# Half of each chunk's power tables added in SBUF before the matrix products of the token stage

## The diff under test

From chunk 1 on, P1 and P2 of half b go to three rotating buffers of their own. VectorE makes both, one chunk ahead; GpSimd then issues a transfer from SBUF to SBUF that adds P2 onto P1 (512 KB read, added to 512 KB), and TensorE waits for it and does two products for half b, not four. In chunks 1 to 3 GpSimd issues it behind G2 of half b, from chunk 4 on ahead of that. GpSimd makes P2 of half a (VectorE in chunk 1). Half a, and all of chunk 0, keep four products. Waits on TensorE go by halves. Five of the eleven pieces for the norms are loaded before the stage by one transfer; three are squared ahead of the first tables and two behind the second, and the rest go one to a chunk.

```diff
+        HQ, PB_AT = Q // 2, 528
+        PB1, PB2 = ([x[u][:, HQ:Q] for u in range(2)] + [cut(work, PB_AT + k * HQ, HQ)] for k, x in enumerate((P1, P2)))
+        EARLY_NORMS = 5
+        VECTOR_P2 = (1,)
...
+            def sum_b(n):                                      # GpSimd
+                pool.wait_ge(tok_v.sem, tok_v.at(f"P2_{n}b"))
+                pool.dma_start(PB1[n % 3], PB2[n % 3], accum_op=ALU.add).then_inc(s_sum[n % 3], 16)
+            g2(0, "a")
+            g2(0, "b")
+            for n in CHUNKS[1:]:
+                if n not in VECTOR_P2:
+                    p2(n)
+                g2(n, "a")
+                if n >= 4:
+                    sum_b(n)
+                g2(n, "b")
+                if n < 4:
+                    sum_b(n)
...
+            def powers_b(n):                                   # VectorE
+                if n >= 3:
+                    dve.wait_ge(tok_p.sem, tok_p.at(f"mm{n - 3}b"))
+                p1(n, "b", grid(PB1[n % 3]))
+                p2(n, "b", grid(PB2[n % 3]))
...
+            powers_b(1)
+            for n in CHUNKS[1:]:
+                if n >= 2:
+                    dve.wait_ge(tok_p.sem, tok_p.at(f"mm{n - 2}a"))
+                p1(n, "a", grid(P1[n % 2])[:, HALVES["a"]])
+                if n in VECTOR_P2:
+                    p2(n, "a", grid(P2[n % 2])[:, HALVES["a"]])
+                g1(n, "a")
+                if n + 1 < NCHUNK:
+                    powers_b(n + 1)
+                g1(n, "b")
...
+                    if n and x:                                # TensorE
+                        pe.wait_ge(s_sum[n % 3], summed(n))
+                    powers_of = [PB1[n % 3], PB2[n % 3]] if x else [P1[u][:, 0:HQ], P2[u][:, 0:HQ]]
+                    products = [(power, coeff[u][:, x * HQ:(x + 1) * HQ]) for power in (powers_of[:1] if n and x else powers_of) for coeff in (G1, G2)]
                     for hr in range(8):
-                        for k in range(4):
+                        for m, (power, coeff) in enumerate(products):
...
+            act.wait_ge(s_norms, 16)                           # ScalarE
+            for q in range(3):
+                square_norm(act, q)
             act.wait_ge(set_v.sem, set_v.at("mag_first"))
             tables(0)
```

More of the change, by code:

```diff
@@ L223, in build @@
         MAG_ZW = PS.rearrange("p b x -> p (b x)")[:, 0:2 * H * (AW - 1)].rearrange("p (g h a) -> p g h a", g=2, a=AW - 1)
-        RE_BANK, IM_BANK, WARM, WB_BANK = (7, 4), 6, 5, 3
+        RE_BANK, WI_BANK, WARM, WB_BANK = (7, 4), (6, 5), 2, 3
         AL, BE = PS[:, RE_BANK[0], 0:H], PS[:, RE_BANK[0], H:2 * H]
@@ L230, in build @@
         assert Q == HC * PW
+        HQ, PB_AT = Q // 2, 528
+        PB1, PB2 = ([x[u][:, HQ:Q] for u in range(2)] + [cut(work, PB_AT + k * HQ, HQ)] for k, x in enumerate((P1, P2)))
+        EARLY_NORMS = 5
+        NORM_IN = cut(big, Q, EARLY_NORMS, SP_COLS)
+        assert EARLY_NORMS * SP_COLS <= 2 * Q
         s_early, s_dt, s_w, s_c, s_late, s_par, s_rope, s_gate = (
@@ L270, in build, with summed @@
         CHUNKS = range(NCHUNK)
[L272 to L281, removed]
+        s_sum, s_norms = [sem(f"s_sum{r}") for r in range(3)], sem("s_norms")
+        VECTOR_P2 = (1,)
+        def summed(n):
+            return 16 * (n // 3 + (n % 3 > 0))
+        ahead_b = lambda n: [f"{x}_{n + 1}b" for x in ("P1", "P2")] if n + 1 < NCHUNK else []
+        tok_v = steps("tok_v", [f"{x}_0{k}" for k in "ab" for x in ("P1", "P2", "G1")] + ahead_b(0) + [
+            name for n in CHUNKS[1:] for name in [f"P1_{n}a"] + [f"P2_{n}a"] * (n in VECTOR_P2) + [f"G1_{n}a"] + ahead_b(n) + [f"G1_{n}b"]])
+        tok_g = steps("tok_g", ["G2_0a", "G2_0b"] + [
+            name for n in CHUNKS[1:] for name in [f"P2_{n}a"] * (n not in VECTOR_P2) + [f"G2_{n}a", f"G2_{n}b"]])
+        tok_t = steps("tok_t", [f"{x}_{n}" for n in CHUNKS for x in ("re", "wi", "im")])
         tok_e = steps("tok_e", [f"ev{n}{x}" for n in CHUNKS for x in "ab"])
@@ L307, in tok_sync @@
             sp.dma_start(gate_T[:], a["gate_T"]).then_inc(s_gate, 16)
+            sp.dma_start(NORM_IN.rearrange("p k x -> p (k x)"), a["shared"][:, 0:EARLY_NORMS * SP_COLS]).then_inc(s_norms, 16)
             halves = ((slice(0, HALF), slice(HALF, P)), (slice(HALF, P), slice(0, HALF)))
@@ L383, in tables @@
                 if n >= 2:
-                    act.wait_ge(tok_v.sem, tok_v.at(f"G1_{end_of(n - 2)}"))
+                    act.wait_ge(tok_v.sem, tok_v.at(f"G1_{n - 2}b"))
                 for half in range(2):
@@ L389, in tables @@
                     act.wait_ge(set_v.sem, set_v.at("mag"))
[L390 to L394, removed]
+                at = 0 if n == 0 or n in VECTOR_P2 else HC * 4
+                for half in range(2):
+                    last = act.activation(bank(WI_BANK[n % 2], half, 1)[:, :, at:], turned(ROT, n, 1, 1, 2)[:, :, at:], ACT.Copy, scale=(1.0, -1.0)[half])
+                last.then_inc(tok_t.now(f"wi_{n}"), 1)
+                groups = 1 if n == 0 or n in VECTOR_P2 else 2
                 for half in range(2):
                     last = act.activation(turned(IM_ZW, n, half, 0, groups), turned(ROT, n, 1, 0, groups), ACT.Copy, scale=(1.0, -1.0)[half])
-                last.then_inc(tok_t.now(("zi" if n % 2 == 0 else "im") + f"_{n}"), 1)
+                last.then_inc(tok_t.now(f"im_{n}"), 1)
+            act.wait_ge(s_norms, 16)
+            for q in range(3):
+                square_norm(act, q)
             act.wait_ge(set_v.sem, set_v.at("mag_first"))
@@ L403, in tok_scalar @@
             tables(1)
-            load_norm(act, 0)
-            load_norm(act, 1)
+            for q in (EARLY_NORMS, EARLY_NORMS + 1):
+                load_norm(act, q)
+            for q in range(3, EARLY_NORMS):
+                square_norm(act, q)
+            act.wait_ge(nm_square, EARLY_NORMS)
             for n in CHUNKS:
@@ L413, in tok_scalar @@
                         tok_e.now(f"ev{n}{'ab'[x]}"), 1)
-                for q in range(2 * n, min(2 * n + 2, MCH)):
-                    square_norm(act, q)
+                    if x == 0 and EARLY_NORMS + n < MCH:
+                        square_norm(act, EARLY_NORMS + n)
                 if n == NCHUNK - 3:
@@ L421, in tok_scalar, with norm_in @@
                     split(act, 1)
+        def norm_in(q):
+            return NORM_IN[:, q, :] if q < EARLY_NORMS else stage_of(q % 2)
         def load_norm(act, q):
-            if q >= 2:
+            if q >= EARLY_NORMS + 2:
                 act.wait_ge(nm_square, q - 1)
-            act.dma_start(stage_of(q % 2), a["shared"][:, q * SP_COLS:(q + 1) * SP_COLS]).then_inc(nm_load[q % 2], 16)
+            act.dma_start(norm_in(q), a["shared"][:, q * SP_COLS:(q + 1) * SP_COLS]).then_inc(nm_load[q % 2], 16)
         def square_norm(act, q):
-            act.wait_ge(nm_load[q % 2], 16 * (q // 2 + 1))
-            act.activation(stage_of(q % 2), stage_of(q % 2), ACT.Square, accum_out=NORM[:, q:q + 1]).then_inc(nm_square, 1)
-            if q + 2 < MCH:
+            if q >= EARLY_NORMS:
+                act.wait_ge(nm_load[q % 2], 16 * ((q - EARLY_NORMS) // 2 + 1))
+            act.activation(norm_in(q), norm_in(q), ACT.Square, accum_out=NORM[:, q:q + 1]).then_inc(nm_square, 1)
+            if EARLY_NORMS <= q < MCH - 2:
                 load_norm(act, q + 2)
@@ L454, in fast @@
             return by_8(x)[:, n * HC + h0:n * HC + h1, :].unsqueeze(2).broadcast_to([P, h1 - h0, 8, 8])
+        RANGE = {"a": (0, HC // 2), "b": (HC // 2, HC)}
+        HALVES = {k: slice(*r) for k, r in RANGE.items()}
         def tok_gpsimd(pool):
@@ L467, in tok_gpsimd, with part @@
                 pool.tensor_tensor(b1, b1, MAG_B[:, :, h0:h1].rearrange("p a h -> p h a"), ALU.mult).then_inc(set_g.now("mag2" + "ab"[x]), 1)
-            for n in CHUNKS:
-                u = n % 2
-                if n >= 2:
[L471 to L482, removed]
+            def part(x, n, k):
+                return grid(x[n % 2])[:, HALVES[k]]
@@ new lines, in p2, with g2 @@
+            def p2(n):
+                pool.wait_ge(tok_t.sem, tok_t.at(f"im_{n}"))
+                if n == 2:
+                    pool.wait_ge(s_b2[1], 32)
+                if n >= 2:
+                    pool.wait_ge(tok_p.sem, tok_p.at(f"mm{n - 2}a"))
+                pool.tensor_tensor(part(P2, n, "a"), slow(WI_, n, *RANGE["a"]), fast(B2, n, *RANGE["a"]), ALU.mult).then_inc(tok_g.now(f"P2_{n}a"), 1)
+            def g2(n, k):
+                pool.wait_ge(tok_t.sem, tok_t.at(f"im_{n}"))
+                if n % 2 == 0 and n <= 2 and k == "a":
+                    pool.wait_ge(s_v[n // 2], 32)
+                if n >= 2:
+                    pool.wait_ge(tok_p.sem, tok_p.at(f"mm{n - 2}{k}"))
+                pool.tensor_tensor(part(G2, n, k), slow(V, n, *RANGE[k]), fast(ZI, n, *RANGE[k]), ALU.mult).then_inc(tok_g.now(f"G2_{n}{k}"), 1)
@@ new lines, in tok_vector, with p1, p2 @@
+            to = [P, HC // 2, 8, 8]
+            def p1(n, k, out):
```

(45 more changed lines are left out.)

## The computation

```python
def _L0_tok_ref(C, log_dt, log_w_real, w_imag, L):      # H, N, L = 256, 64, 512
    dt = jnp.exp(log_dt)
    Cc = C[..., 0] + 1j * C[..., 1]
    w = -jnp.exp(log_w_real) + 1j * w_imag
    dtA = w * dt[:, None]
    K = dtA[:, :, None] * jnp.arange(L)
    Cm = Cc * (jnp.exp(dtA) - 1.0) / w
    K = jnp.einsum('chn,hnl->chl', Cm, jnp.exp(K))
    return 2 * K.real
```

## Where the time went without the edit

| what | value |
|---|---|
| time, median of 3 | 830.52 us (828.70 to 833.54) |
| the profiled execution | 835.92 us, span 834.1 us, mean granted clock 0.973 |
| TensorE busy | 758.9 us (91%) |
| VectorE busy | 489.1 us (59%) |
| GpSimd busy | 346.4 us (42%) |
| ScalarE busy | 310.3 us (37%) |
| line 662, first to last start on TensorE | 45.4 to 108.2 us |

### Its profile

One profiled execution on the slowest core, in us unless ns is written; L12 is line 12 of the kernel. 1 busy time (PEld: TensorE's weight loads), 2 busy tenths in 40 slices (PEclk: granted clock), 3 DMA queues, 4 the chain that ended last, 5 costly groups with the idle time before them and its releaser, 6 DMA issues.

```text
span 834.1 us, 19002 instructions
## 1 busy us (share of the span) xinstructions
PE 758.9 (91%) x6723; PEld 474.8 (57%) x6724; DVE 489.1 (59%) x922; ACT 310.3 (37%) x600; POOL 346.4 (42%) x362
## 2 busy tenths in 40 slices
PE   0099998989889999999999989999999999999985
PEld 0099996645455454564555535656656565666652
DVE  7987658387884766657954524554444444444442
ACT  6767425144224261544423403333232322323221
POOL 2278651151480030400067743545455554455433
PEclk9999997679999999999999999999999999999998
DMA  5342171035345051777353457978768777676753
GB/s 219 71 134 80 42 248 52 22 101 127 70 137 103 27 153 53 186 204 171 97 140 86 129 119 180 174 136 137 149 121 139 132 136 137 133 143 123 122 98 52
DMA packets 127534, 101.84 MB, mean 122 GB/s; under 512 B 96016, under 2 KB 96144, under 8 KB 126960
## 3 DMA queue, kind: packets, MB, share of 16 engines
q1 hardware_dynamic: 99984, 45.74, 23.8%
q0 software_dynamic: 14240, 30.06, 19.9%
q10 hardware_dynamic: 13248, 25.17, 10.8%
HBM read 48.46 MB, written 28.15 MB: 92 GB/s over the span
## 4 chain that ended last, share of the span: by engine, by line
PE 75%; DVE 9%; DMA 6%; POOL 4%; issue 3%; ACT 2%; SPq 0%; POOLq 0%; DVEq 0%; ACTq 0%
PE PS L2213 11%; PE PS L2215 11%; PE PS L2214 11%; PE PS L1159 9%; PE PS L1160 9%; PE PS L1161 9%; PE PS L662 6%; PE PS L819 3%; DMA out_dram<-work 2%; PE PS L2236 2%; PE PS L1376 1%; DVE big L1519 1%; DVE work L1524 1%; POOL big L482 1%; DMA big<-x_dram,work 1%
## 5 line engine op out<-in xcount | busy, mean ns | idle before, releaser
L2213 PE MATMUL PS<-big,work 128*128 x493 | 165.8, 336 | 5.0 <-DMA work<-big 2.7
L2214 PE MATMUL PS<-big,work 128*128 x493 | 165.7, 336 | 0.0
L2215 PE MATMUL PS<-big,work 128*128 x493 | 165.7, 336 | 0.0
L2385 POOL DMA_INDIRECT out_dram<-work x55 | 88.1, 1602 | 115.5 <-DMA out_dram<-work 62.3
L2278 ACT ACTIVATE work<-PS 128x768 f16<-128x768 f16 x55 | 44.6, 810 | 163.9 <-PE PS L2236 163.9
L2327 DVE SCALAR_TENSOR_TENSOR work<-work 128x352 f16<-128x352 f32 x55 | 32.2, 586 | 89.6 <-ACT work L2285 89.6
L1768 POOL DMA_INDIRECT slots_dram<-work x48 | 48.9, 1019 | 79.8 <-DVE work L2129 61.4
L2369 POOL DMA_INDIRECT big<-x_dram,work x55 | 55.3, 1005 | 46.3 <-POOL work L2366 46.3
L2213 PEld LDWEIGHTS PS<-big,work 128*128 128x128 f16 x493 | 48.5, 98 | 39.8 <-issue 6.2
L2215 PEld LDWEIGHTS PS<-big,work 128*128 128x128 f16 x493 | 48.4, 98 | 36.3
L2214 PEld LDWEIGHTS PS<-big,work 128*128 128x128 f16 x493 | 48.4, 98 | 33.6
(11 more groups left out here) (282 smaller groups left out, 1628.1 us busy)
## 6 DMA issues: line engine op xcount, KB each, us to landing
big<-in_weights ACTq DMA_DIRECT2D x33, 272.0 KB, 3.9
work<-in_weights ACTq DMA_DIRECT2D x31, 272.0 KB, 3.1
work<-in_shared ACTq DMA_DIRECT2D x28, 256.0 KB, 3.2
x_dram<-big SPq DMA_DIRECT2D x24, 256.0 KB, 2.3
out_dram<-big SPq DMA_DIRECT2D x24, 256.0 KB, 2.4
big<-big SPq DMA_DIRECT2D x4, 384.0 KB, 4.7
big<-in_par SPq DMA_DIRECT2D x1, 1185.0 KB, 10.5
big<-in_c_real SPq DMA_DIRECT2D x1, 1024.0 KB, 5.6
```

Source lines behind the costliest of these rows:

```text
L2213: pe.matmul(out, x_high, w_high, start=start, stop=False)
L2214: pe.matmul(out, x_high, w_low, start=False, stop=False)
L2215: return pe.matmul(out, x_low, w_high, start=False, stop=stop)
L2385: pool.indirect_dma_start(out_d, bass.IndirectOffsetOnAxis(ap=S_NUM[u][:, 0:1], axis=0), YO[u], None, compute_op=ALU.add).then_inc(s_add[u ...
```

## Measured

The edit saved 0.56% of the run time.

The changed kernel took 824.67 us (median of 20 runs, 818.92 to 838.09), the kernel before 828.10 us (20 runs) beside it. The ratio is 0.9944, with a 95% interval of 0.9919 to 0.9968: 4.6 us off, between 2.7 and 6.7 (828.1 times one less the ratio). Runs that were disturbed are left out of the ratio, which is why it says more than the 3.4 us between the medians. The profiled execution took 824.98 us, its span 823.2 us.

What follows compares the result with a forecast made beforehand. The prediction took TensorE to bound the token stage; 13.3 us of its work left out, less 3 to 6 us for GpSimd's pace and transfer waits, gave about 9 us off: 822 us, range 815 to 831.

Steps and rivals of the forecast that it cites:

- The work left out: Token stage, TensorE: halving half b's products in seven chunks takes 1.89 us off each, 13.3 us in all.
- GpSimd's pace and the wait for transfers: Token stage: GpSimd sets the pace at 6.5 us a chunk, half b waits on transfers; 3 to 6 us back.
- The sum: Token stage: 13.3 us less 3 to 6 us, a stage end near 99.5 us instead of 108.4.
- The rival of a slower kernel, by an adding transfer of 18 us: Token stage: adding transfer takes 18 us, three-buffer ring runs at 8.8 us a chunk, kernel 839 us; slower: chance 0.12.
- The early squares change nothing: Squares made early for the norms lie in ScalarE's idle time and change nothing.
- Everything behind the stage moves up with it: Behind the token stage: what follows is bound by TensorE and moves up with the stage's end, about 9 us off.

## Afterwards

### Why the prediction came out near the time, and by which wrong steps

What it said: 822 us, 815 to 831, from TensorE's work cut by 13.3 us, less 3 to 6 us for GpSimd's pace and for waiting on the transfers, with the stage ending near 99.5 us. The kernel took 824.67 us against 828.10, 4.6 us less by the ratio (2.7 to 6.7). The main cause of the outcome: 13.3 us of TensorE's work were left out, and the stage kept 6.1 of them, because TensorE ran out of instructions behind the adding transfers (4.9 us) and then ran for a while at the lower clock (1.7 us). The direction held and the time lies in the range, but partly by luck: the range holds the kernel before's 828.10 us as well, and 822 was counted from a first 830.52 us, 2.4 us above the later median. The gain was half of the 9 us forecast, and the step that was to give back 3 to 6 us named the wrong causes.

- **The work left out: right.** A chunk has 192 records of products in place of 256 and takes 5.77 us in place of 7.64. 448 records less at 7.58/256 us are 13.3 us.
- **GpSimd's pace and the wait for transfers, 3 to 6 us: wrong for this kernel.** The terms are sized well: GpSimd needs 6.7 us a chunk (6.5 forecast; one P2 ends at 75.77 us, the next at 82.43), and the adding transfers land in 6.1 us (6 to 8 estimated). But TensorE waited only 0.4 us for a transfer in the whole stage, and for GpSimd not at all: it was so late itself that GpSimd waited 1.2 us for it ahead of the last chunk's P2. With the transfers cut to 64 columns, and the same operations, issues and waits on GpSimd, TensorE was no longer late; then it waited 1.4 us for GpSimd at chunks 6 and 7 and 0.9 us for a transfer, and the stage ended at 96.9 us. So the forecast mechanism is real, comes to 2.3 us there, and is covered here by a larger one.
- **What took the gain, missing from the sum: TensorE ran out of instructions while the adding transfers filled the DMA engines.** It stood still for 5.4 us in five stops inside runs of products, where the program has no wait and the profile names no cause (it puts them down to "issue"); the kernel before has no such stop. 4.9 us of it, four stops, come after the first adding transfer has begun. At the longest, an adding transfer took 87.6% of the 16 engines from 78.9 to 82.1 us; no packet of the instruction queue started in that time, one did right behind it, and TensorE, out of work from 82.41 us, went on at 84.65 us. With the full transfers kept and the products not waiting for them, the stops were 5.6 us; with such transfers added to the kernel before, they rose from 0 to 5.6 us and its time from 828.02 to 835.44 us; with plain transfers, which fill the engines for half as long, they fell to 0.7 and 1.0 us in two traces; with transfers of 64 columns there were none. What lies inside the DMA engines, that is, why the fetch gets no turn, no record shows.
- **The clock, also missing.** Behind the 2.24 us stop the granted clock had a mean of 0.66 from 85 to 90 us, so 1.7 us were lost at 1.2 GHz. It happened again where the products did not wait for the transfers, with a longest stop of 2.1 us, and not in the stages whose stops were 1.5 us or shorter. No run varied the stop alone.
- **The sum, put right from the start of chunk 1.** That start comes 0.6 us earlier (54.11 us, not 54.67), as VectorE makes P2 of chunk 1 and TensorE no longer waits for GpSimd there. 13.3 and 0.6, less 5.0 of more idle time (4.9 of stops and 0.4 for a transfer, where there had been 0.3), 1.7 of clock, and some 0.8 that five interruptions cost beyond their rows (128 records between two of them take 3.95 us, 128 of 512 in a row 3.79), are 6.4 us; the stage ended 6.1 us earlier, at 102.3 us and not at 108.4.
- **The rival of a slower kernel, by an adding transfer of 18 us: it did not come.** The transfers landed in 5.7 to 6.1 us. (Its 26 us per three chunks are 8.7 us a chunk, not 8.8.)
- **The early squares change nothing: right.** They run in ScalarE's gap before the stage, and the first tables start at 38.27 us, 0.04 us later than before.
- **Everything behind the stage moves up with it: not settled.** 6.1 us lies inside the measured 2.7 to 6.7. A second trace of the kernel before had the stage's end at the same 108.5 us and a span 8.2 us shorter than the first, with a mean clock of 0.97 and not 0.77 from 125 to 200 us; single traces can't tell whether 1 or 2 us are given back there.

Of instruction fetching the Trainium skill ("Runtime: NRT & Kernel Launch", section Instruction fetch mechanics) says that each sequencer fetches 16 KiB blocks of 256 instructions through its own DMA queue while it executes, and that the cost of passing a block's end is mostly hidden. The kernel before agrees, with no stop inside a run over 16 such packets; the changed kernel, with 5.4 us of them over 12, shows where it stops being hidden. Of a reduce-scatter between cores, the Trainium skill ("Collectives: The Full Stack", section The bandwidth ceiling: the fold count and why AG ≠ RS ≠ AR) says that its reduce step isn't slowed by the arithmetic but by reading two sources, and comes to half of the rate of an all-gather, which copies. The size agrees here, with 6.1 us to landing against 3.1 us for a plain transfer; that the second read is the reason, no run here shows.

### What to carry to other kernels

Where TensorE runs many short products back to back, its instructions come over the same DMA engines as the data: a transfer that fills them for 3 us can cost more by stopping the instruction stream than by its own landing. Idle time by "issue" in the middle of a run of products, with a packet of the instruction queue right behind a burst of data, is how it looks in a profile. "Issue" where a run starts can be an ordinary wait for another engine (0.5 us for VectorE here), so look at which record it stands before. And an engine that seems to have time to spare may only be hidden by a larger stop: GpSimd's pace showed, with 1.4 us, once the stops were gone. An adding transfer between SBUF buffers fills the engines for about twice as long as a plain one of the same bytes (20.6 against 9.6 us here), so when weighing it against work on TensorE, price that too.

### What had not been expected of the hardware

- Ordinary loads of 256 KB that took 18.4% of the DMA engines over the stage of the kernel before left no stop inside a run; of seven adding transfers (88 to 91% for 3.1 to 3.5 us in three of them), four were followed by stops, 4.9 us in all.
- A stop of 2.1 to 2.2 us in the stage was followed by some 3.4 us of granted clock at the lower level, in both kernels that had one; stops of up to 1.5 us were not.
- By their ends, GpSimd's issue of an adding transfer takes 0.85 us of its time (from 77.67 to 78.52 us), though the next product is recorded as starting 0.6 us behind it; a plain transfer's issue has a span of 0.6 us. TensorE went on some 0.1 us behind the recorded ends of the products (84.34 and 84.45 us, 91.00 and 91.09 us, with transfers of 64 columns).
